# Router weights as the stationary operand with 512 moving tokens, and a last down product in two halves

## The edit

Both routers' products: the router's weights, high and low parts side by side and repeated in four quadrants of 32 columns, stand still in TensorE, and the 512 tokens of a group move, high part and then low part. The logits come out with tokens on the free axis. ScalarE copies each quadrant of partitions its own tiles' columns (four copies a group, which add the second router's bias), and a VectorE transpose in blocks of 32 turns them to tokens on partitions. The condition's logits come from one product of their own and are added by VectorE. The last group's down product runs in two halves of 256 tokens in two banks, and each half has its addition and its store. The lists of steps of all engines are in another order; `ones` becomes fp32 and some buffers share memory.

```diff
@@ VectorE @@
+            def turn_logits1(g):
+                dve.wait_ge(own1_ready, g + 1)
+                v.transpose(tok1[:, g * TG:(g + 1) * TG, :].rearrange("p t e -> p (t e)"),
+                            own1[:, g * TG * Q:(g + 1) * TG * Q]).then_inc(tok1_ready, 1)
@@ route(part, n), n == 0 @@
-                    dve.wait_ge(logit1_ready, part + 1)
-                    v.reduce_sum(l1[:, ts, :], logits(L1_BANKS[part], 0, tiles, E).rearrange("p t s e -> p t e s"),
-                                 AX.X).then_inc(step1, 1)
+                    dve.wait_ge(tok1_ready, 1 if part == 0 else GROUPS)
+                    dve.wait_ge(given_ready, 1)
+                    v.tensor_tensor(v2[:, ts, :], given[:, ts, :], tok1[:, ts, 0:E], ALU.add).then_inc(step1, 1)
+                    after(1)
+                    v.tensor_tensor(l1[:, ts, :], v2[:, ts, :], tok1[:, ts, E:2 * E], ALU.add).then_inc(step1, 1)
@@ pick(g, n), n == 0 @@
-                    v.reduce_sum(l2[:, :, :], logits(y_bank, 0, TG, NB).rearrange("p t s e -> p t e s"), AX.X)\
-                        .then_inc(step2, 1)
+                    dve.wait_ge(own2_ready, g + 1)
+                    v.transpose(tok2.rearrange("p t e -> p (t e)"), own2[g % 2].rearrange("p t r -> p (t r)"))\
+                        .then_inc(tok2_ready, 1)
+                    dve.wait_ge(tok2_ready, g + 1)
+                    v.reduce_sum(l2[:, :, :], tok2.rearrange("p t (s e) -> p t e s", s=2), AX.X).then_inc(step2, 1)
@@ last_result(half) @@
-                dve.wait_ge(o_ready, FC * GROUPS)
+                dve.wait_ge(o_ready, FC * (GROUPS + half))
@@ VectorE's list, its start @@
             clear_warm()
+            router1_high()
             x0_low()
+            router1_low()
+            router2_high()
             win0_low()
             condition()
-            routers_high()
-            router1_low()
+            turn_logits1(0)
+            router2_low()
+            ranks()
+            route(0, 0)
             times_up(0, 0)
-            route(0, 0)
@@ ScalarE @@
+            def own_logits1(g):
+                act.wait_ge(logit1_ready, g + 1)
+                logits = l1_bank(g).rearrange("p (t r) -> p t r", t=TG)
+                to = own1[:, g * TG * Q:(g + 1) * TG * Q].rearrange("p (t r) -> p t r", t=TG)
+                for q in range(QUADS):
+                    last = a.activation(to[quadrant(q), :, :], logits[quadrant(q), :, quadrant(q)], ACT.Copy)
+                last.then_inc(own1_ready, 1)
+
+            def own_logits2(g):
...
+                for q in range(QUADS):
+                    last = a.activation(own2[g % 2][quadrant(q), :, :], logits[quadrant(q), :, quadrant(q)], ACT.Identity,
+                                        bias=br_sb[quadrant(q), :])
+                last.then_inc(own2_ready, 1)
@@ TensorE @@
-            def route_group(part, g):
+            def route_group(g):
                 pe.wait_ge(x_hi_ready, g + 1)
...
-                for t in range(g * TG, (g + 1) * TG):
-                    tile_logits_hi(L1_BANKS[part], E, t - PART1[part].start, t, x_hi, wt_hl)
...
+                t_.matmul(l1_bank(g)[:, :], flat(wt_hl), group(x_hi, g), start=True, stop=False)
+                t_.matmul(l1_bank(g)[:, :], flat(wt_hl), group(x_lo, g), start=False, stop=True).then_inc(logit1_ready, 1)
@@ router2(g) @@
-                for t in range(TG):
-                    tile_logits_hi(y_bank, NB, t, t, y_hi[g % 2], wr_hl)
-                for t in range(TG):
-                    tile_logits_lo(y_bank, NB, t, t, y_lo[g % 2], wr_hl)
-                t_.matmul(logits(y_bank, 0, TG, NB)[:, :, 0, :], ones[:, :],
-                          br_hl[:, :].unsqueeze(1).to_broadcast([128, TG, NB]),
-                          start=False, stop=True, skip_group_check=True).then_inc(logit2_ready, 1)
+                t_.matmul(y_bank[:, :], flat(wr_hl), y_hi[g % 2][:, :], start=True, stop=False)
+                t_.matmul(y_bank[:, :], flat(wr_hl), y_lo[g % 2][:, :], start=False, stop=True).then_inc(logit2_ready, 1)
@@ the last down product @@
+            def last_down_hi(c, half):
+                at, to = slice(c * 128, (c + 1) * 128), last_out(half)
...
+                t_.matmul(to, w2_hi[:, at], r_hi[:, c, HALVES[half]], start=(c == 0), stop=False)
+                t_.matmul(to, w2_lo[:, at], r_hi[:, c, HALVES[half]], start=False, stop=False)
+
+            def last_down_lo(c, half):
+                pe.wait_ge(r_lo_ready, FC * (GROUPS - 1) + c + 1)
+                t_.matmul(last_out(half), w2_hi[:, c * 128:(c + 1) * 128], r_lo[:, c, HALVES[half]],
+                          start=False, stop=(c == FC - 1)).then_inc(o_ready, 1)
@@ TensorE's list, its start @@
             first_hi(0, 1)
             first_hi(0, 0)
+            route_group(0)
             first_lo(0, 0)
+            give_condition()
+            first_hi(1, 1)
             first_lo(0, 1)
-            first_hi(1, 1)
...
-            route_group(0, 0)
-            route_condition(0)
...
@@ TensorE's list, its end @@
+            last_down_hi(0, 1)
             penalise(3, 3)
-            ffn_down_hi(3, 0)
...
-            ffn_down_lo(3, 3)
+            last_down_hi(0, 0)
+            last_down_hi(1, 1)
+            last_down_hi(1, 0)
+            last_down_hi(2, 0)
+            last_down_hi(2, 1)
+            last_down_hi(3, 1)
+            last_down_hi(3, 0)
+            last_down_lo(0, 0)
+            last_down_lo(1, 0)
+            last_down_lo(2, 0)
+            last_down_lo(3, 0)
+            last_down_lo(0, 1)
+            last_down_lo(1, 1)
+            last_down_lo(2, 1)
+            last_down_lo(3, 1)
```

More of the change, by code:

```diff
@@ L18 @@
 LEAK = 0.01
-WT, WR, B2, WG, COND, BR, BR_LAST, EYE, QUAD, IOTA, SMALL_COLS = (
-    sum((E, NB, 1, E, B, NB, NB, B, 4, E)[:i]) for i in range(11))
+WT, WR, B2, BR, WG, COND, EYE, QUAD, IOTA, SMALL_COLS = (
+    sum((E, NB, 1, 1, E, B, B, 4, E)[:i]) for i in range(10))
 Q = 32
@@ L82, in build @@
         r_hi, r_lo = sb("r_hi", [128, FC, TOKENS], f32r), sb("r_lo", [128, FC, TOKENS], f32r)
-        ones = sb("ones", [128, 128], f32r)
+        ones = sb("ones", [128, 128])
         bdiag = sb("bdiag", [128, B, E])
@@ L90, in build @@
         z1 = sb("z1", [128, TILES])
-        l1, d1, e1, e1b, v1, v3, second, wun = (
-            sb(n, [128, TILES, E]) for n in ("l1", "d1", "e1", "e1b", "v1", "v3", "second", "wun"))
+        l1, d1, e1, e1b, v1 = (sb(n, [128, TILES, E]) for n in ("l1", "d1", "e1", "e1b", "v1"))
+        v3, second, wun, wgt = l1, d1, e1b, v1
+        own1, tok1 = w_turn, spare.rearrange("p (t e) -> p t e", e=Q)
+        own2, tok2 = [sb(f"own2{i}", [128, TG, Q]) for i in range(2)], sb("tok2", [128, TG, Q])
         mx2, z2, rz2 = (sb(n, [128, TG]) for n in ("mx2", "z2", "rz2"))
@@ L108, in build @@
         at_thin = at_wide + 3 * TILES * E
-        first, v2, wgt = (scratch(at_wide + i * TILES * E, TILES, E) for i in range(3))
+        first, v2, given = (scratch(at_wide + i * TILES * E, TILES, E) for i in range(3))
         mx1, rank1, m2nd, rank2 = (o_bank[:, at_thin + i * TILES:at_thin + (i + 1) * TILES] for i in range(4))
@@ L127, in z_bank, with last_out, l1_bank @@
             return bank[(5, 4)[c % 2]]
[L129 to L136, removed]
+        def last_out(half):
+            return (y_bank, bank[3])[half][:, HALVES[half]]
+        def l1_bank(g):
+            return bank[(5, 4)[g % 2]]
         PART1 = (slice(0, TG), slice(TG, TILES))
-        STEPS1, STEPS2 = 18, 10
+        STEPS1, STEPS2 = 19, 10
         x_in = [sem(f"x_in{g}") for g in range(GROUPS)]
@@ L401, in _ @@
             x_high(3)
-            h_high(0, 0)
-            experts()
             gates(0, 3)
             gates(0, 4)
+            experts()
+            own_logits1(1)
+            own_logits1(2)
             gates(1, 0)
             later_high(0)
+            own_logits1(3)
+            h_high(0, 0)
             gates(1, 1)
             h_high(0, 1)
-            exp1(1)
             gates(1, 2)
             h_high(0, 2)
+            exp1(1)
+            gates(1, 3)
             h_high(0, 3)
-            gates(1, 3)
             h_high(0, 4)
-            h_high(1, 0)
             gates(1, 4)
             later_high(1)
-            later_high(2)
[L420 to L432, removed]
+            h_high(1, 0)
+            gates(2, 0)
+            y_high(0)
+            b1_high()
+            gates(2, 1)
+            own_logits2(0)
+            gates(2, 2)
+            h_high(1, 1)
+            exp2(0)
+            gates(2, 3)
+            h_high(1, 2)
+            h_high(1, 3)
+            gates(2, 4)
+            h_high(1, 4)
+            gates(3, 0)
+            h_high(2, 0)
+            pen_rows(0)
+            y_high(1)
+            later_high(2)
             relus(0, 0)
-            h_high(2, 0)
+            gates(3, 1)
+            h_high(2, 1)
+            own_logits2(1)
             relus(0, 1)
-            h_high(2, 1)
-            y_high(1)
```

(209 more changed lines are left out.)

235 lines of the change are left out of this document (109 added, 126 removed).

## The computation

```python
# stage 1: experts, x is [2048, 128]
logits = (x @ wt.T + repeat(cond @ wg.T)) / 2            # [2048, 8]
scores = softmax(logits); topk_w, topk_idx = top_k(scores, 2); topk_w /= topk_w.sum(-1)
y = sum_k topk_w * ((leaky(x @ w_gate[e]) * (x @ w_up[e])) @ w_down[e])
y = y + (leaky(x @ sw_gate) * (x @ sw_up)) @ sw_down
# stage 2: blocks
prob = softmax(y @ w_router + b_router); mask = top_k(prob, 4) as 0/1   # [2048, 16]
h = relu(y @ w1.T + b1)                                  # [2048, 512], 16 blocks of 32
out = x + (h * mask per block) @ w2.T + b2
```

## Baseline

| | |
|---|---|
| measured time, median of 3 | 91.85 us (91.77 to 92.07) |
| the profiled execution's own time | 92.07 us |
| its span in the profile | 90.3 us |
| TensorE busy | 85.3 us (94%), 392 matmuls |
| VectorE busy | 64.3 us (71%) |
| ScalarE busy | 47.2 us (52%) |
| GpSimd busy | 43.1 us (48%) |
| granted TensorE clock | 1.0 of full speed in the whole span |
| share of TensorE in the chain that ended last | 78% |

### Its profile

One profiled execution on the slowest core, in us unless ns is written; L12 is line 12 of the kernel. 1 busy time (PEld: TensorE's weight loads), 2 busy tenths in 40 slices (PEclk: granted clock), 3 DMA queues, 4 the chain that ended last, 5 costly groups with the idle time before them and its releaser, 6 DMA issues.

```text
span 90.3 us, 1336 instructions
## 1 busy us (share of the span) xinstructions
PE 85.3 (94%) x392; PEld 68.5 (76%) x392; DVE 64.3 (71%) x207; ACT 47.2 (52%) x97; POOL 43.1 (48%) x48
## 2 busy tenths in 40 slices
PE   5999999799999999999999999999999999999950
PEld 4748979568878987888889888888788888887830
DVE  0048389998997788788764789674999538872970
ACT  0566396064788214489972560457674624337600
POOL 7319598439589954919997550005573000000000
PEclk9999999999999999999999999999999999999999
DMA  0899920000000000000000000000003003000024
GB/s 27 193 367 403 405 111 0 0 0 11 0 0 0 0 0 0 0 0 4 0 0 7 0 0 0 0 0 0 4 0 118 5 0 116 0 0 0 0 82 151
DMA packets 2742, 4.52 MB, mean 50 GB/s; under 512 B 432, under 2 KB 1328, under 8 KB 2736
## 3 DMA queue, kind: packets, MB, share of 16 engines
q1 hardware_dynamic: 2160, 4.00, 12.5%
q10 hardware_dynamic: 576, 0.45, 1.7%
HBM read 3.40 MB, written 1.05 MB: 49 GB/s over the span
## 4 chain that ended last, share of the span: by engine, by line
PE 78%; DMA 8%; DVE 5%; SPq 2%; ACT 2%; issue 1%; DVEq 0%
PE bank L880 13%; PE bank L882 12%; PE bank L881 12%; DMA x_raw<-x_t 8%; PE bank L984 5%; PE bank L978 5%; PE bank L979 5%; PE bank L968 4%; PE bank L1027 4%; PE bank L1040 4%; PE bank L1046 4%; PE bank L1041 4%; PE bank L891 2%; PE bank L886 2%; DVE den L535 1%; SPq L191 1%
## 5 line engine op out<-in xcount | busy, mean ns | idle before, releaser
L234 POOL TENSOR_TENSOR h_lo<-h,h_hi 128x512 fp32r<-128x512 f32 x19 | 24.4, 1298 | 14.7 <-ACT h_hi L343 14.6
L334 ACT ACTIVATE act_g<-bank 128x512 f32<-128x512 f32 x20 | 11.8, 594 | 8.8 <-PE bank L882 8.4
L880 PE MATMUL bank<-x_hi,win_hi 128*128 128x512 f32 x36 | 14.6, 407 | 0.5 <-DVE gu L578 0.5
L595 DVE SCALAR_TENSOR_TENSOR r_lo<-bank,r_hi 128x512 fp32r<-128x512 f32 x16 | 10.7, 681 | 5.0 <-ACT r_hi L371 5.0
L882 PE MATMUL bank<-x_lo,win_hi 128*128 128x512 f32 x36 | 14.1, 392 | 0.0
L881 PE MATMUL bank<-x_hi,win_lo 128*128 128x512 f32 x36 | 14.1, 391 | 0.0
L343 ACT ACTIVATE h_hi<-h 128x512 fp32r<-128x512 f32 x20 | 12.3, 626 | 2.8 <-DVE h L586 2.7
L586 DVE TENSOR_TENSOR h<-bank,gu 128x512 f32<-128x512 f32 x16 | 11.0, 687 | 3.0 <-PE bank L968 2.8
L371 ACT ACTIVATE r_hi<-bank 128x512 fp32r<-128x512 f32 x16 | 9.0, 597 | 7.3 <-PE bank L1027 7.1
L578 DVE TENSOR_TENSOR gu<-bank,act_g 128x512 f32<-128x512 f32 x16 | 10.8, 675 | 0.1
L880 PEld LDWEIGHTS bank<-x_hi,win_hi 128*128 128x128 f32 x36 | 6.8, 188 | 2.8 <-issue 1.2
(11 more groups left out here) (114 smaller groups left out, 160.0 us busy)
## 6 DMA issues: line engine op xcount, KB each, us to landing
x_raw<-x_t SPq DMA_DIRECT2D x4, 256.0 KB, 6.5
sel_sb<-select SPq DMA_DIRECT2D x1, 768.0 KB, 7.1
out<-x_raw SPq DMA_DIRECT2D x3, 256.0 KB, 2.0
w_raw<-w_t SPq DMA_DIRECT2D x2, 256.0 KB, 7.7
win_raw<-w_in ACTq DMA_DIRECT2D x3, 128.0 KB, 4.8
wdn_raw<-w_down SPq DMA_DIRECT2D x1, 320.0 KB, 7.5
win_raw<-w_in SPq DMA_DIRECT2D x2, 128.0 KB, 4.5
out<-x_raw SPq DMA_DIRECT2D x2, 128.0 KB, 1.9
```

What stands on the lines that cost most here:

```text
L234: p.tensor_tensor(h_lo[g % 2][:, c, :], h[g % 2][:, c, :], h_hi[g % 2][:, c, :].bitcast(f32), ALU.subtract).then_inc(h_lo_ready, 1)
L334: a.activation(act_g[:, c, :], g_bank(g, c)[:, :], ACT.Prelu, alpha=LEAK).then_inc(gate_ready, 1)
L595: v.scalar_tensor_tensor(r_lo[:, c, :], z_bank(f, c)[:, :], 0.0, r_hi[:, c, :].bitcast(f32), ALU.max, ALU.subtract).then_inc(r_lo_ready, 1)
L880: t_.matmul(dst, w_hi, m_hi, start=True, stop=False)
```

## Forecast, written ahead of the run

The prediction took TensorE as the bound, busy 85.3 us of a 90.3 us span. It summed 91.85 - 3.7 + 1.2 (opening) + 0.6 (waits, half products) to about 89.9 us, range 88.5 to 91.4 us.

## Timing with the edit

The kernel now needs 3.7% less time.

The kernel after takes 88.5 us (median of 4, 88.1 to 88.8) against 91.96 us, a ratio of 0.963 with a 95% interval of 0.958 to 0.968. The profiled execution took 88.1 us, its span is 86.1 us.

The account below looks back on a forecast made before the run.

Parts of the forecast that it names:

- The sum: Whole kernel: 3.7 us off from routers, condition and end, against 1.2 us in the opening and 0.6 us of waits.
- The routers' products: Both routers: 0.46 us saved per second-router group, about 0.33 us per first, 3.2 us together; condition products perhaps 0.1 us.
- The last product in halves: Kernel's end: the first half's addition is done before the last product, bringing the last store forward by 0.39 us.
- The opening: Start: first router's cast and 0.67 us low part precede the first tokens' and weights' low parts; 1.2 us new TensorE idle.
- The waits in the middle: Middle and end: 0.6 us allowed for waits, with more products between last router and penalty, and for half products.
- The strongest way to the other side: Four second routers: longer chain leaves TensorE waiting about 1 us in each, ending near 92.7 us; slower given 0.10.
- has room for: ScalarE: 32 small quadrant copies of 0.31 us each, or 10 us, were said to fit.

## Review

### Why the prediction was right on the direction, and what it sized wrongly

It forecast 89.9 us, in a range of 88.5 to 91.4 us, and 88.5 us was measured: the direction was right, and the time lies on the lower edge of the range. The sum had 3.7 us of gain and 1.8 us of new waits; the gain was a little larger, and more than half of the waits did not come. Both errors go the same way, so they add up, and the time lies at the edge.

**The main cause.** The kernel is faster because the routers take TensorE about 3.9 us instead of 7.7 us (the starts of one product to the next, added up over both traces), and because the new lists of steps cover the longer way of the logits. These 3.8 us and 0.4 us at the end of the kernel make up the 4.2 us by which the spans of the two profiled executions differ. Neither the new routers nor the new lists do it alone, as they were placed here. The four combinations measured, at full clock:

| | old lists | new lists |
|---|---|---|
| old routers | 91.9 us | 91.2 us (with the split last product) |
| new routers | 97.55 us (last product not split) | 88.5 us |

With the new lists the new routers save 2.7 us, with the old lists they cost 5.65 us. Issuing all router products a second time in the kernel after added 3.7 us of TensorE work and 3.0 us of time, so most of the routers' time on TensorE is the kernel's time.

**The routers' products: right, somewhat low.** The prediction read eight products of a group at 0.35 and 0.44 us and a bias product at 0.13 us, and put two products of 0.23 us in their place, for 3.2 us, and 0.1 us for the condition. The traces give 7.7 - 3.9 = 3.8 us; the first router's groups took 0.85 us where 0.79 was read off the second's, and the condition's products took 0.5 us before and 0.2 us after. A product with 16 moving columns or fewer costs 0.09 to 0.11 us here, one with 512 costs 0.23 us: 32 times the columns for two to three times the time. The Trainium skill says in "TensorE: Matmul & The Clock Gate", section "Back-to-back issue gap", that in a stream where each matmul has its weight load the spacing is set by both, and gives some 81 ns at 128 columns and 131 ns at 512. The traces agree that the spacing falls far less than the columns, and not with the sizes: 0.09 to 0.11 us at 16 columns or fewer is already more than its 81 ns, and 0.23 us at 512 more than its 131 ns. The measured ones count here. That it is the weight load which sets them was not tested.

**The last product in halves: right.** Forecast 0.39 us, since the first addition would no longer stand behind the last product. With the halves alone in the kernel before, 0.3 us came off at full clock, and the stretch from the last product to the end of the span fell from 3.27 to 2.90 us. Half products of 256 tokens took 0.12 us, about half of 0.23 us.

**The opening: 1.2 us forecast, 0.4 to 1.0 us traced.** The prediction took 0.67 us for the low part of the first router's weights, from where that step stood before, and set 1.2 us of new idle time for TensorE. From the first product to the first product of the third pair of experts' weights, TensorE took 2.46 us before for 10 products of 0.23 us, so it lost 0.2 us:

```profile
6.06 0.74 PE L925 MATMUL bank<-x_hi,win_hi 128*128 128x512 f32 x2
...
8.52 0.39 PE L880 MATMUL bank<-x_hi,win_hi 128*128 128x512 f32 x1
```

In the profiled execution of the kernel after it was 3.97 us for 14 products and the condition's, a loss of 0.6 us, so 0.4 us are new. That execution had luck. The low part is not of a fixed length: it was 0.18 us there, where it started at 6.21 us, 0.03 us ahead of GpSimd's first subtraction. With the router products issued twice it started 0.15 us behind that subtraction and took 0.72 us, and a weight load of TensorE waited 0.97 us for it instead of 0.26 us. With the copies made twice it started 0.07 us behind and took 0.72 us as well, in an opening that has the steps of the kernel after up to the first extra copy. In these two runs TensorE lost 1.0 and 1.2 us in the opening, 0.8 and 1.0 us more than before, and that is close to the forecast. This is what "SBUF — State Buffer" of the Trainium skill states in "Who interferes with whom": a VectorE instruction with two inputs in SBUF contends with a GpSimd instruction that reads SBUF, and the order of issue decides which one waits. The lengths agree with it.

**The waits in the middle: the term that was too large.** 0.6 us were allowed for waits in the middle and at the end. Up to the last product TensorE was idle for 1.7 us before and 1.8 us after (87.01 - 85.27 and 83.16 - 81.33), the opening included, so in the profiled executions opening and middle together cost about 0.1 us where 1.8 us were set. Behind the opening the only new wait of note is 0.4 us for the penalties' row at 59 us, and 0.2 us of an old one went. The medians differ by 3.5 us where the profiled spans differ by 4.2 us. The profiled execution was the fastest of the four after, by 0.35 to 0.7 us. A low part that started behind GpSimd's subtraction would cost about that, but the other three were not traced, so this is not shown.

**The strongest way to the other side.** It was said that four copies, a transpose and a reduction might let TensorE wait a microsecond at each second router, for 92.7 us. This did not happen in the new lists, but it was the real risk and was put too small and in one place only. With the old lists TensorE has nine waits behind its start for ScalarE, VectorE and GpSimd, in both stages, and one whose end the trace does not explain, 7.7 us in all, and the time is 97.55 us. And where the new lists get four more copies at each router they take 101.0 us with the copies ahead of the real ones, and 98.0 us at full clock with them behind. The second number shows that it is not only the router's own chain that counts: ScalarE works through its list in order and feeds TensorE with nearly every step, by the activations that free the gates' bank above all (4.8 us of waits in that last run). ScalarE was busy for 67% of the span and yet had no room for another microsecond at these places. That ScalarE "has room for" 10 us of copies, as the prediction argued from its busy share, was true of the share alone. In the new lists the new routers saved 2.7 us of the 3.8 us that they take from TensorE, in the old ones they cost 5.65 us.

What stays open: which engine's list carries the most of the new order, and what a better placing of the new steps in the old lists would give. Neither was tried.

### What to carry to other kernels

A change that takes work from the busiest engine and gives another one small steps in between has to be judged together with the order of all lists: here the same products were worth 2.7 us off in one order and 5.65 us on in another. A busy share says nothing of the room at one place; look at which wait ends last there, and double the added steps once to see their price. Where the busiest engine is TensorE, small weights that many tokens must meet can better stand still: eight products with 8 or 16 moving columns took 0.81 to 0.89 us here and two with 512 took 0.45 us, at the price of four copies and a transpose elsewhere.

### What the hardware showed that was not expected

- VectorE's subtraction of 128 by 32 elements from SBUF took 0.18 us where it started 0.03 us ahead of a GpSimd subtraction of 0.8 us, in the kernel after, and 0.72 to 0.74 us in the three runs where it started 0.04 to 0.15 us behind one. VectorE's cast that comes next, with one input in SBUF, took 0.73 us in the kernel after and 0.18 us in the run with the router products twice, both with GpSimd at work; what decides its length was not tested.
- Small ScalarE copies of 32 partitions by 128 elements out of PSUM took 0.27 us plain and 0.36 us with a bias from SBUF, and out of SBUF 0.31 us plain and 0.40 us with a bias.
- In the profiled execution of the kernel with the old routers in the new lists TensorE waited 0.56 and 0.63 us between 5.3 and 7.4 us, and from some 8.1 to 11.5 us its granted clock was at the lower of its two levels, 1.2 GHz. That execution took 92.84 us where five others, at full clock, took 91.2 us. Its stretches from 7 us on (us, PE busy, PEld, DVE, ACT, POOL, granted clock, DMA share, GB/s):

```profile
7.00:8.00 1.00, 0.65 (x6) 0.68 (x7) 1.00 (x3) 0.63 (x2) 1.00 (x3) 1.00 1.00 414
8.00:9.00 1.00, 1.00 (x6) 0.90 (x6) 0.96 (x6) 0.13 (x1) 1.00 (x2) 0.56 0.99 397
9.00:10.00 1.00, 1.00 (x5) 0.90 (x4) 1.00 (x2) 0.41 (x1) 1.00 (x1) 0.50 1.04 408
```

The kernel with the router products twice had waits of 0.48 and 0.57 us in the same stretch and kept the upper level, 2.4 GHz. So these rows don't tell what makes it fall.
